# Output, projection, x1 and m by token, with y normalised in front of m_lo

## The edit

With the tokens on the partitions, the output product, the projection, x1, the residual and the result now lie by token. In these two products the activations are the stationary operand (blocks of 128 tokens) and the weights stream, 256 columns at a time. The eight transposes of x1 go. m is normalised by token straight from its moments, goes to memory as two 16-bit halves and comes back turned by a DMA. The gain ga is multiplied into Wo (once for each batch, by GpSimd, with Wo loaded again); gb is a broadcast row by which VectorE multiplies the count, and GpSimd adds the count to x1. The projection stands behind all eight fc chunks, in two passes over the blocks. In the last slot the projection writes each block into a PSUM half of its own. VectorE takes y's statistics ahead of the normalising of x, and normalises y in front of m_lo. The output leaves by token.

```diff
 @@ sync
+            def m_to_memory(t):
+                n = t - FIRST["m"]
+                sp.wait_ge(m_halves_ready, 2 * n + 2)
+                wait(sp, m_in, 16 * n)
+                sp.dma_start(m_planes.rearrange("(c p j) d -> p c (j d)", p=P, j=2),
+                             m_halves.rearrange("p c j d -> p c (j d)")).then_inc(m_halves_out, 16)
+            def m_to_channels(t):
+                n = t - FIRST["m"]
+                sp.wait_ge(m_lo_ready, t)
+                sp.wait_ge(m_halves_out, 16 * n + 16)
+                sp.dma_start_transpose(m[:, :, :].bitcast(U16), m_planes).then_inc(m_in, 16)
...
                 if live(s, A) and not goes_back("y", s):
                     planes_to_memory(s + A)
                     planes_to_tokens(s + A)
...
                 if live(s, B) and not goes_back("m", s):
-                    statistics_out("m", s + B)
-                if live(s, B) and not goes_back("m", s):
-                    statistics_in("m", s + B)
+                    m_to_memory(s + B)
+                    m_to_channels(s + B)
+                if s % 2 == 0 and live(s, A):
+                    reload_wo(s // 2 + 1)
...
+                if s % 2 == 0 and live(s, 0):
+                    load_gb(s // 2)
                 if live(s, A) and not goes_back("y", s):
                     statistics_out("y", s + A)
                     statistics_in("y", s + A)
 @@ gpsimd
+            def add_count(s, p):
+                t, r = s + E, (p + E) % RING
+                wait(pool, count_scaled, t + 1)
+                flat = "q a b -> q (a b)"
+                nc.gpsimd.tensor_tensor(x1[:, r, :, :].rearrange(flat), x1[:, r, :, :].rearrange(flat),
+                                        spikes[:, :, :].rearrange(flat), ALU.add).then_inc(result_ready, 1)
+            def wo_times_gain(b):
+                pool.wait_ge(wo_in, 16 * b + 16)
+                pool.wait_ge(ga_in, 16 * b + 16)
+                nc.gpsimd.tensor_tensor(raw_wo, raw_wo, over_blocks(ga_row, H),
+                                        ALU.mult).then_inc(wo_scaled, 1)
...
                 if live(s, 0):
                     low(s, 4)
+                if live(s, B) and not goes_back("m", s):
+                    upper_m(s)
+                if live(s, 0) and not ends(s):
+                    low(s, 5)
                 if live(s, A):
                     inverse_std("y", s + A)
-                if live(s, 0):
-                    low(s, 5)
 @@ vector
+            def normalise_m(s, p):
+                t = s + B
+                dve.wait_ge(rstd_ready["m"], t + 1)
+                wait(dve, m_halves_ready, 2 * (t - FIRST["m"]))
+                dve.wait_ge(wo_lo_ready, t // PER_BATCH + 1)
+                for c in range(C):
+                    last = nc.vector.scalar_tensor_tensor(
+                        m_tok[:, c, :], x1[:, (p + B) % RING, c, :], moments["m"][:, 0, c:c + 1],
+                        moments["m"][:, 1, c:c + 1].to_broadcast([P, D]), ALU.subtract, ALU.mult)
+                last.then_inc(m_tok_ready, 1)
...
                 if live(s, E):
                     spike_pass(s, 2)
-                    spike_pass(s, 3)
                 if live(s, B):
                     attn_residual(s, p)
-                if live(s, E):
-                    spike_pass(s, 4)
-                if live(s, B):
                     stats_of("m", s, p)
                     stats_settled("m", s)
                     moments_of("m")
                 if live(s, E):
-                    last_residual(s, p)
+                    spike_pass(s, 3)
+                if live(s, B):
+                    normalise_m(s, p)
+                if live(s, E):
+                    spike_pass(s, 4)
+                    scale_count(s)
                 if ends(s):
                     last_hidden(s)
+                if live(s, A):
+                    stats_of("y", s, p)
+                    stats_settled("y", s)
+                    moments_of("y")
...
-                if live(s, B) and goes_back("m", s):
-                    normalise_by_token("m", s, p)
-                elif live(s, B):
-                    normalise("m", s, p)
+                if live(s, A) and not goes_back("y", s):
+                    normalise("y", s, p)
                 if live(s, B):
                     m_low(s, p)
-                if live(s, A) and not goes_back("y", s):
-                    normalise("y", s, p)
 @@ tensor
+            def block_product(out, c, weights, start, stop, low_ready=None):
+                for i, (x, w) in enumerate(weights):
+                    if low_ready and i == len(weights) * 2 // 3:
+                        wait(pe, *low_ready)
+                    last = nc.tensor.matmul(out[:, c * D:(c + 1) * D], x[:, c * P:(c + 1) * P], w,
+                                            start=start and i == 0, stop=stop and i == len(weights) - 1)
+                return last
+            def proj_passes(k):
+                return [(sq_hi[:, k, :], proj_hi[:, k, :]), (sq_hi[:, k, :], proj_lo[:, k, :]),
+                        (sq_lo[:, k, :], proj_hi[:, k, :])]
+            def project(s, first):
+                if first == 0:
+                    wait(pe, count_scaled, s)
+                for k in range(F):
+                    if first == 0:
+                        pe.wait_ge(sq_lo_ready, s * F + k + 1)
+                    for c in (first, first + 2):
+                        last = block_product(drive, c, proj_passes(k), k == 0, k == F - 1)
+                if first:
+                    last.then_inc(proj_done, 1)
...
                 if live(s, 0):
-                    hidden(s, q, 3)
-                    hidden(s, q, 4)
-                if live(s, B):
-                    x1_to_tokens(s, p)
+                    for k in range(3, 6):
+                        hidden(s, q, k)
                 if live(s, A):
                     wait(pe, y_ready, s + A + 1)
                     gates(s, p)
                 if live(s, 0):
-                    hidden(s, q, 5)
+                    hidden(s, q, 6)
+                    hidden(s, q, 7)
...
                 if live(s, 0):
                     project(s, 0)
-                    project(s, 1)
-                    hidden(s, q, 6)
-                    project(s, 2)
-                    hidden(s, q, 7)
-                    project(s, 3)
...
                 if live(s, 0):
-                    for k in range(4, F):
-                        project(s, k)
+                    project(s, 1)
```

More of the change, by code:

```diff
@@ L142, in adaln_block @@
         var_eps = {k: sb(f"var_eps_{k}", [P, C]) for k in "xym"}
-        rows = {k: sb(f"rows_{k}", [P, 2, T]) for k in "xym"}
+        rows = {k: sb(f"rows_{k}", [P, 2, T]) for k in "xy"}
         by_token = sb("by_token", [P, 2, C, D])
@@ L257, in o_sums, with last_block @@
             return pair[1] if before(s) else pair[0]
-        def x1_tokens(s):
-            return pair[1] if before(s) else pair[0]
         def y_tokens(s):
             return pair[1] if isinstance(s, int) and s == -2 else drive if before(s) else pair[0]
+        def last_block(c):
+            return half(pair[c // 2], c % 2)
         mod_sums = [pair[0], drive, fc_ps]
+        MOD_CHANNELS = [(0, 4), (6, 8), (8, 10)]
+        MOD_ROWS = [None, GAIN_A, GAIN_B]
         def half(ap, k):
@@ L278, in adaln_block, with m_bits, over_blocks @@
         y_planes = nc.dram_tensor("y_planes", [2 * D, T], U16, kind="Internal").ap()
-        stat_rows = {k: nc.dram_tensor(f"stat_rows_{k}", [2, T], F32, kind="Internal").ap() for k in "xym"}
+        m_planes = nc.dram_tensor("m_planes", [2 * T, D], U16, kind="Internal").ap()
+        gains = nc.dram_tensor("gains", [2, BATCHES, D], F32, kind="Internal").ap()
+        stat_rows = {k: nc.dram_tensor(f"stat_rows_{k}", [2, T], F32, kind="Internal").ap() for k in "xy"}
+        def m_bits(j):
+            return m_tok[:, :, :].bitcast(U16).rearrange("q c (d j) -> q j c d", j=2)[:, j, :, :]
+        def over_blocks(row, blocks=C):
+            return row[:, :].unsqueeze(1).to_broadcast([P, blocks, D])
         @block.sync
@@ L446, in slot @@
                         low(s, k)
+                if ends(s):
+                    low(s, 5)
+                if live(s, E) and s < NT:
+                    add_count(s, p)
+                if s == NT:
+                    last_blocks(p)
+                if s % 2 == 0 and live(s, A):
+                    wo_times_gain(s // 2 + 1)
                 if live(s, S):
                     inverse_std("x", s + S)
+                if s % 2 == 0 and live(s, A):
+                    wo_low(s // 2 + 1)
             def weight_low(hi_count, raw, hi, lo):
@@ L462, in then, with hold_from_zero @@
                 pool.wait_ge(mod_fixed, fixed[0])
[L464 to L471, removed]
+            def hold_from_zero(i):
+                row = gain_rows[:, i, :]
+                then(nc.gpsimd.tensor_scalar(gain_mag, gain_mag, GAIN_FLOOR, None, ALU.max))
```

(130 more changed lines are left out.)

223 lines of the change are left out of this document (132 added, 91 removed).

## What the kernel has to compute

```python
# x (8, 1024, 256); c (8, 256); D = 256, hidden 1024, 16 heads
mod = silu(c) @ wmod                      # per batch: sa, ca, ga, sb, cb, gb
ga, gb = sign(g) * maximum(abs(g), 0.25)  # for both gains
h = layernorm(x) * (1 + ca) + sa
q, v = h @ Wq.T, h @ Wv.T
state = decay_scan(v, decay)              # along the tokens
y = layernorm(q * state) * ln_gamma + ln_beta
x = x + ga * ((y * silu(h @ Wg.T)) @ Wo.T)
m = layernorm(x) * (1 + cb) + sb
f = square(relu(m @ W_fc.T)) @ W_proj.T
x = x + gb * (spikes of 5 leaky integrate-and-fire steps driven by f) / 5
```

## Where the time went without the edit

| | before |
|---|---|
| median of 3 runs | 609.12 us (604.92 to 610.16) |
| profiled execution | 608.45 us, span 606.6 us |
| granted TensorE clock, mean | 0.996 |
| PE busy | 583.7 us (96%), 2585 matmuls |
| PE weight loads | 466.9 us (77%) |
| DVE (VectorE) busy | 493.7 us (81%) |
| ACT (ScalarE) busy | 397.9 us (66%) |
| POOL (GpSimd) busy | 337.5 us (56%) |
| chain that ended last, by engine | PE 75%, DVE 15%, DMA 3%, POOL 3%, issue 2% |
| DMA | 73.00 MB, 58420 packets |

### Profiler output for the unedited kernel

One profiled execution on the slowest core, in us unless ns is written; L12 is line 12 of the kernel. 1 busy time (PEld: TensorE's weight loads), 2 busy tenths in 40 slices (PEclk: granted clock), 3 DMA queues, 4 the chain that ended last, 5 costly groups with the idle time before them and its releaser, 6 DMA issues.

```text
span 606.6 us, 7345 instructions
## 1 busy us (share of the span) xinstructions
PE 583.7 (96%) x2585; PEld 466.9 (77%) x2585; DVE 493.7 (81%) x843; ACT 397.9 (66%) x563; POOL 337.5 (56%) x260
## 2 busy tenths in 40 slices
PE   7979899999999999999999999999999999998995
PEld 6856787877778888788888887788888888887873
DVE  5698679989597988979798996979799798857266
ACT  4444868667566885766677685677768577567470
POOL 2672755837567473757558474755846474444350
PEclk9999999999999999999999999999999999999998
DMA  8412334354443435464354535334444543020000
GB/s 342 173 76 105 104 88 160 102 174 105 120 159 106 173 77 202 105 161 123 105 181 99 168 105 163 121 115 172 114 153 105 173 106 104 2 70 0 36 35 35
DMA packets 58420, 73.00 MB, mean 120 GB/s; under 512 B 40464, under 2 KB 40464, under 8 KB 58128
## 3 DMA queue, kind: packets, MB, share of 16 engines
q1 hardware_dynamic: 58096, 71.75, 38.9%
q10 hardware_dynamic: 288, 0.79, 0.4%
HBM read 50.34 MB, written 15.37 MB: 108 GB/s over the span
## 4 chain that ended last, share of the span: by engine, by line
PE 75%; DVE 15%; DMA 3%; POOL 3%; issue 2%; ACT 1%; SPq 0%; DVEq 0%; ACTq 0%
PE drive L1063 24%; PE fc_ps L1021 24%; PE pair L1021 22%; PE pair L1028 3%; DVE spikes L786 1%; POOL var_eps_y L410 1%; DVE stats_m L729 1%; DMA hidden_f<-w_mod 1%; DVE z_lo L839 1%; DVE state L794 1%; DVE stats_y L729 1%; DVE stats_x L729 1%; DVE by_token L775 1%; POOL sq_lo L419 1%; DVE x L803 1%
## 5 line engine op out<-in xcount | busy, mean ns | idle before, releaser
L419 POOL TENSOR_TENSOR sq_lo<-hidden_f,sq_hi 128x512 fp32r<-128x512 f32 x126 | 206.0, 1645 | 153.5 <-ACT sq_hi L542 153.5
L532 ACT ACTIVATE hidden_f<-fc_ps 128x512 f32<-128x512 f32 x128 | 75.2, 588 | 49.6 <-PE fc_ps L1021 49.1
L1063 PE MATMUL drive<-sq_hi,proj_hi 128*128 128x512 f32 x256 | 102.4, 400 | 4.7 <-DVE x L803 2.6
L1021 PE MATMUL fc_ps<-m_hi,fc_hi 128*128 128x512 f32 x256 | 101.7, 397 | 0.2 <-ACT m_hi L577 0.2
L1063 PE MATMUL drive<-sq_lo,proj_hi 128*128 128x512 f32 x256 | 101.5, 397 | 0.0
L1021 PE MATMUL fc_ps<-m_hi,fc_lo 128*128 128x512 f32 x256 | 101.5, 397 | 0.0
L1063 PE MATMUL drive<-sq_hi,proj_lo 128*128 128x512 f32 x256 | 101.5, 396 | 0.0
L542 ACT ACTIVATE sq_hi<-hidden_f 128x512 fp32r<-128x512 f32 x128 | 80.6, 630 | 3.7 <-DVE hidden_f L853 0.2
L1021 PE MATMUL fc_ps<-m_lo,fc_hi 128*128 128x512 f32 x256 | 81.0, 397 | 0.1
L538 ACT ACTIVATE hidden_f<-hidden_f 128x512 f32<-128x512 f32 x124 | 78.3, 633 | 3.9
L1021 PE MATMUL pair<-h_hi,qvg_hi 128*128 128x512 f32 x176 | 71.5, 406 | 0.8 <-DVE state L794 0.4
(11 more groups left out here) (126 smaller groups left out, 1046.7 us busy)
## 6 DMA issues: line engine op xcount, KB each, us to landing
xt<-x_tok SPq DMA_DIRECT2D x16, 512.0 KB, 5.4
xc<-x_ch SPq DMA_DIRECT2D x16, 512.0 KB, 6.9
out_ch<-x SPq DMA_DIRECT2D x15, 512.0 KB, 5.4
h<-x_ch SPq DMA_DIRECT2D x14, 512.0 KB, 6.2
rows_x<-stat_rows_x SPq DMA_DIRECT2D x14, 512.0 KB, 4.5
rows_m<-stat_rows_m SPq DMA_DIRECT2D x14, 512.0 KB, 3.9
y_planes<-by_token SPq DMA_DIRECT2D x13, 512.0 KB, 2.8
rows_y<-stat_rows_y SPq DMA_DIRECT2D x13, 512.0 KB, 4.5
```

The source lines that it names most:

```text
L419: nc.gpsimd.tensor_tensor(sq_lo[:, k, :], sq[:, k % SQ, :], sq_hi[:, k, :].bitcast(F32), ALU.subtract).then_inc(sq_lo_ready, 1)
L532: nc.scalar.activation(relu[:, k % RELU, :], half(fc_ps, k % 2), ACT.Relu).then_inc(relu_ready, 1)
L1021: last = nc.tensor.matmul(out, w[:, columns:columns + P], x, start=i == 0, stop=i == n - 1)
L1063: last = nc.tensor.matmul(half(drive, j), w[:, k, j * P:(j + 1) * P], x[:, k, :], start=k == 0 and i == 0, stop=k == F - 1 and i == 2)
```

## A guess before measuring

TensorE was taken to bound the steady slots at 34.8 us. The sum was 609 + 3 (products) + 10 (stall) - 2.5 (tail) - 1 = about 618, leaned to 616 us for a lighter stall; range 594 to 634.

## On the chip

The edit cost 12.9% of the run time.

The changed kernel took 686.57 us (684.02 to 688.62, 4 runs) beside 608.53 us of the kernel before in the same comparison: 1.129 of its time, interval 1.122 to 1.136. It is 78.0 us slower, where 616 us was forecast.

The account below looks back on a forecast made before the run.

Parts of the forecast that it names:

- a stall the prediction had seen: VectorE's m_lo behind y's normalising ends 2.3 us into the next slot; fc stalls about 1.3 us, 10 to 15 in all.
- The price of the short products: Projection and output on TensorE: 120 products of 256 columns at 0.128 us each make a slot 35.0 us, 0.2 more.
- the prediction's rival: Products at 0.117 us and y's rows in time save 17 us over the slots: 590 us; faster by over 1%, 0.27.
- "About even" for the prologue: Before the slots: the prologue loses a turn and gains the gains' trip through memory, about even.
- The tail: After the slots: last spikes 256 wide instead of 512, last projection not waiting for spikes, about 2.5 us gained together.

## Afterwards

### Why the prediction was wrong

**The main cause, 37 of the 78 us, is VectorE's order, a stall the prediction had seen and put far too small.** It said that m_lo, behind the normalising of y, would end 2.3 us into the next slot and that fc would wait 1.3 us in eight to twelve slots, 10 to 15 us in all. With m_lo put back in front of y, and nothing else changed, the changed kernel took 649.50 us instead of 686.57: the order costs 37.1 us. The same exchange alone in the kernel before took it from about 609 to 641.10 us in the one run compared, so the order does this by itself. In the changed kernel fc waited for m_lo nine times, 25.9 us in all, where the prediction's sum had used 10. The term had two parts that I had mis-sized or left out:

- At the end of even slots the rows for y land only as the next slot begins (340.70 and 340.56), not 1.4 us ahead. m_lo then ends 4.0 us into that slot and fc waits 3.0 us. In odd slots the rows came earlier (379.69, where the next slot begins at 382.51), and fc hardly waits there, 0.76 us at most. The mean of these two, 1.3 us ahead of the slot's end, is about what was forecast, but only the late ones cost time. The main difference is SyncE's queue: in even slots Wo, ga and gb are issued ahead of y's statistics. With these three behind the statistics and all else as in the change, the kernel took 661.60 us, 25 us less.
- I did not price TensorE's clock. Behind the 3.02 us of idleness the granted clock was 0.50, and eight products took 3.68 us instead of 8 x 0.234 = 1.87: 1.8 us more for a wait of 3.0. After a wait of 5.03 us (98.5 to 103.5) the clock stood at 0.50 from 104 to 108 us. Between 100 and 600 us it stood at 0.50 in seven stretches, 34 us together, each beginning during or within 1.5 us behind such a wait; half of that, some 17 us, is an estimate of what they cost beyond the waits. The kernel before had 1.00 in every slot, so no row of it could price this. The Trainium skill, page "TensorE: Matmul & The Clock Gate", section "What's actually happening", has this gate as binary, 1.2 or 2.4 GHz, by how busy the array has been; the trace agrees, with 0.50 and 1.00, and in the slots 0.50 only during or shortly behind a wait.

**The price of the short products was right in kind, and the sum left it 1.2 us a slot too dear.** I took 0.128 us for a product of 256 columns; 24 of them took 2.84 us, 0.118 each, half of the 0.234 of a long one. 84 x 0.234 + 120 x 0.118 = 33.8 us, 1.0 us under the 34.8 of the slot before, where 35.0 was forecast. Here one half of the prediction's rival came true, that products at half the price save the whole turn of x1; its other half, rows for y in time, did not, and the time went the other way.

**What stands in front of the projection was missing from the sum.** The prediction priced the projection's products and not its new place. Before, the projection was spread between fc chunks at 1.41 us a chunk; now one pass over two blocks wants all eight low parts in 5.7 us, and it begins only after the count has been scaled on VectorE, behind m_tok. With m_lo first, each slot still waited about 1.5 us for the count and 1.5 us for sq_lo; with the 33.8 us of products that is the measured slot of 37.0 us. This is 2.1 us a slot more than before, 25 us over twelve slots. Putting the count ahead of m_tok as well brought 649.50 down to 639.78 us. Bringing the low parts forward as well took every wait off the projection and cost time, 656.57 us: then the ring m_tok, m through memory, y's statistics through memory on the same queue, VectorE, next m_tok is 38.5 us long, and TensorE waits for it. With y's statistics also moved ahead of m's transposed read the kernel took 669.61 us: that read took 5.7 us in the median instead of 4.2, and fc waited 36.8 us in all for m_hi. So the by-token layout, in every order tried, stayed above the kernel before; that its two trips on one queue are the floor is what these two traces suggest, and no run took one of the trips away.

**Prologue and tail.** "About even" for the prologue was wrong: the first m_lo starts at 63.13 us against 55.71. The gain rows go to memory and come back in 5.51 us and GpSimd multiplies Wo and fixes the second gain behind that, in the chain of waits. The tail was forecast 2.5 us shorter. The last block's spike passes did shrink, 0.44 us each instead of 0.70, but from the end of the last projection of slot 14 to the end the kernel takes 32.7 us (654.1 to 686.8) instead of 30.8 (575.8 to 606.6). From 665.7 to 671.8 us VectorE's squares and low parts stand in its chain of waits, where before TensorE ran from 583.6 to 599.3 us without a break.

**Direction and sum.** Slower was forecast with a chance of 0.53, for the right reason in part. The range ended at 634 us, 53 us too low. The sum took the lower end of its own 10 to 15 us for the stall and a further 1 us off that nothing in it accounts for; 2.3 less 0.9 is 1.4 us, not 1.3; and 289.8 us, read as the time at which y's moments are ready, is the start of that operation, which ends at 290.1. None of these matters beside the 37 us. The error was to let a stall that recurs in a pipeline be worth its idle time alone, and to count only the one new wait that the title of the change pointed at.

### What to carry to other kernels

Where an in-order engine has two pieces of work, one ready and needed at once, one that still waits for a transfer, the ready one goes first: 1.2 us of m_lo behind 2.5 us of y cost 37 us in all, because the wait between them came along. When a layout makes products shorter at the same price, look next at what feeds them: how fast a pass now wants its operands, and which elementwise step has come to stand before its first product. And removing the last visible wait of the busiest engine need not shorten a slot if a ring of transfers has nearly the same length; measure that ring before moving the order about.

### What the runs showed of the hardware

- Products of 128x128 with 256 columns ran at 0.118 us each with a new weight load for every one, almost exactly in proportion to 0.234 us for 512 columns; the load was hidden.
- A TensorE wait of 3.0 us was followed by some 3.4 us at a granted clock of 0.50, while waits of 1.4 us at the projection, repeated in every slot, left it at 1.00 throughout. The length of the wait alone did not decide it: in the kernel before with y first, one of 2.31 us was followed by 0.50 and one of 2.85 us by 1.00 (timeline and windows below). And in the prologue of the changed kernel the clock read 0.55 and 0.59 in the windows from 10 to 14 us, although TensorE had been busy since 7.7 us, first with products of 8 columns and transposes of 128.

```profile
128.09 1.22 PE L1021 MATMUL fc_ps<-m_lo,fc_hi 128*128 128x512 f32 x2 [2.31 <-DVE m_lo L829]
...
204.65 0.73 PE L1021 MATMUL fc_ps<-m_lo,fc_hi 128*128 128x512 f32 x2 [2.85 <-DVE m_lo L829]
```

```profile
128.00:130.00 2.00, 1.91 (x5) 1.52 (x6) 2.00 (x3) 0.62 (x2) 0.00 (x0) 0.50 0.95 233
206.00:208.00 2.00, 2.00 (x10) 1.62 (x9) 2.00 (x2) 1.76 (x4) 0.00 (x0) 1.00 0.94 332
```

- VectorE's m_tok took 1.65 us for its four blocks in the prologue and 2.70 us in slot after slot. There its first block took 1.52 us instead of the 0.47 of the others, and the next began just behind the end of GpSimd's sq_lo beside it (364.13 to 365.43 us). No run took sq_lo away from beside it, so that it is the cause is read off the times and not shown by a change. The timelines of VectorE and of GpSimd:

```profile
364.20 2.70 DVE L913 SCALAR_TENSOR_TENSOR m_tok<-x,moments_m 128x256 f32<-128x256 f32 x4 [1.69 <-POOL moments_m L476]
```

```profile
364.13 1.30 POOL L482 TENSOR_TENSOR sq_lo<-hidden_f,sq_hi 128x512 fp32r<-128x512 f32 x1
```

The Trainium skill, page "GPSIMD Engine Reference", section "Key points", says that GpSimd shares its SBUF interfaces with VectorE and contends with VectorE instructions of two SBUF inputs. The trace agrees: m_tok reads x1 and the moments from there, and in the slots its first block stayed until GpSimd's instruction was over.
